# Perceiver blocks on one Trainium2 core: unpadded self-attention keys, void scores from value columns, and weight loads put in another order

## Chip, cores and metric

The kernel runs on 1 core of a Trainium2 chip. The metric is the device time in microseconds (us) of one execution, as the median of several. It is written by hand in engine programs: TensorE (PE), VectorE (DVE), ScalarE (ACT), GpSimd (POOL) and SyncE (SP, which issues every DMA), each with its own instruction stream, tied together by semaphores. All data is 32-bit float.

## What is computed

64 sequences of 64 tokens (width 256) with a context of 256 tokens each pass through six residual steps; each takes the layer norm of x. The first stage of the kernel holds the first two:

```python
# cross attention, 16 heads of 64
xn = layernorm(layernorm(x)) * ln_gamma + ln_beta
q = xn @ w_q;  k, v = split(context @ w_kv)
x = x + (softmax(q k^T / 8) v @ w_out + b_out) * tanh(gate[0])
# self-attention with a void token, 16 heads of 16
q, k, v = split(layernorm(x) @ w_qkv)                # then void_k, void_v are appended as a 65th key
temperature = max(1 + |attention_trace| * temperature_factor, 1)
attn = softmax((q [k; void_k]^T) * 256**-0.5 / temperature)
x = x + (attn [v; void_v]) @ w_out + b_out
```

The second stage is a mixture of experts; the third holds a cross attention with a relative position bias (made from 32 buckets), a self-attention with a selection of keys per row, and a linear layer.

## The kernel before, in words

**First stage (A).** 32 rounds of two sequences (128 token rows). A round is written once per engine as `round_a(r, attend, ahead, context_ahead)`: it attends for round r and at the same time (`ahead`) makes keys, values and queries of the cross attention for round r + 1. TensorE's order is written out by hand: `heads()` (scores, a key fill and transposed probabilities per pair of heads, eight times), then the tuple `steps`. A *fill* is a product into one of two PSUM banks, `left` and `right`; ScalarE's moves empty them (`fill_made`, `fill_moved`), and the argument `back` says how many of the last moves a fill need not wait for. Before the rounds there is a warm-up round, `round_a(-1, False, True, True)`: two transposes of the context, eight `keys(i)` (each in `left`, with `back` 0), eight values, the normalized x and two query fills.

In the self-attention `own_queries_keys()` makes q and k in four tiles of 128 rows each. A tile holds four heads in slots of 32 rows, 16 of them zero, since the weights `wqk_pad` are padded so. `own_values()` makes v, `own_scores()` the 32 x 2 small score products and then four products of q with `void_k` (128 x 16, block diagonal) into `void_ps`; VectorE takes the maximum over both, subtracts it, and ScalarE exponentiates (`own_exp`). ScalarE scales q by `qscale` while it moves it. The values are exchanged between the two halves of the partitions by two DMAs (`cross_values`), which SyncE issues once `own_values` has been moved; `own_outputs()` waits for them.

**Loads.** SyncE's list is in program order. It loads identity, first context and x, the weights of stage A (one counter, `a_weights_loaded`), then the small constants of the last stage (`c_small_loaded`: position bias, head gates, variance), the next context and x, the weights of the last stage (`load_c`), and after a store of the bias row to DRAM 128 loads of shifted bias rows into `rel`. Then comes its loop: load x of round r + 2, exchange the values of round r, load the context of round r + 2, store the result of round r. TensorE begins with the bias row's product, which waits for `c_small_loaded`, and then waits for all of `a_weights_loaded`; VectorE does six small set-up operations and ScalarE two before their warm-up rounds.

**Last stage (C).** Here too rounds overlap; TensorE waits for the weights, for `cb_loaded`, `c_scaled` and `c_setup` before `round_c(-2)`. VectorE does its set-up (scale the linear weights, gates, `restart`) before the normalization of the first x and `round_c(-2)`.

Lines of the profile that matter: L561 (`load`), L617, L622, L653, L659 (SyncE's loads, store and exchange), L914 (context transposes), L901 (`products` of stage A), L947 (scores), L1032 and L1034 (own scores and void scores), L1054 (own outputs), L1550 (ScalarE's moves), L1927 (last set-up operation), L2202 and L2482 (set-up and first normalization of stage C).

## Time and profile before

| | us |
|---|---|
| median of 3 runs | 4072.2 (4069.29 to 4073.89) |
| the profiled execution, its time | 4070.59 |
| its span, first to last instruction | 4068.8 |
| TensorE busy | 3590.0 (88%) |
| VectorE busy | 2365.3 (58%) |
| ScalarE busy | 1720.6 (42%) |

Mean granted clock of TensorE: 0.96 of full speed. Stage A ends at about 2150 us, the last stage starts at about 2538. In the profile PE is the matmul, PEld its weight load, SPq the SyncE queue's DMA issues; a 32-bit product shows as two MATMUL instructions. `L901 PE MATMUL banks<-cT,wkv` reads: line 901, output tile, input tiles; "128*128 128x512" is the shape of the weights and of the output; `x4` the number of instructions merged into the row. What stands in brackets is idle time before the row and what ended it.

### The profile page before, as it was taken

The page shows a single profiled execution, that of the slowest core. Times are in us where ns is not written, and L with a number is a line of the kernel's source. Part 1 is how long each engine was busy: PE and PEld are TensorE (multiplying, and loading weights), DVE is VectorE, ACT ScalarE, POOL GpSimd, SP SyncE. Part 2 cuts the span into 40 slices and gives each one's busy share as a digit, 9 for nine tenths or more (in the row PEclk, how much of TensorE's full clock was granted, in tenths as well). Part 3 has the DMA queues.
Part 4 walks back from the last instruction along what each step waited for, and adds up shares of the span by engine and source line. Part 5 has one row for each costly group of instructions (what it writes and reads, how often), then busy time and mean ns, then how long its engine had stood idle before and what let it go on. Part 6 is the DMA issues. An engine that isn't in the chain of part 4 may idle for free.

```text
span 4068.8 us, 94692 instructions
## 1 busy us (share of the span) xinstructions
PE 3590.0 (88%) x35362; PEld 2421.5 (60%) x35362; DVE 2365.3 (58%) x6829; ACT 1720.6 (42%) x4613; POOL 219.4 (5%) x361
## 2 busy tenths in 40 slices
PE   3899999999999999999987887788888888888885
PEld 1566666666666666666655665556665666566653
DVE  0334344343443434434345555399989989998997
ACT  1334334343343433434332222455555555555552
POOL 0000000000000000000000000000100010001000
PEclk9999999999999999999998999899999999999996
DMA  4100000000000000000004111000000000000000
GB/s 105 28 17 10 18 10 17 17 10 18 10 17 17 10 18 10 17 17 10 17 6 101 35 41 42 24 24 18 19 21 23 18 19 21 23 18 19 21 12 7
DMA packets 118454, 92.22 MB, mean 23 GB/s; under 512 B 36176, under 2 KB 117376, under 8 KB 117632
## 3 DMA queue, kind: packets, MB, share of 16 engines
q1 hardware_dynamic: 118400, 91.50, 8.3%
q8 instruction: 34, 0.56, 0.1%
q14 instruction: 20, 0.16, 0.0%
HBM read 70.47 MB, written 12.60 MB: 20 GB/s over the span
## 4 chain that ended last, share of the span: by engine, by line
issue 88%; POOL 4%; PE 3%; DVE 2%; SPq 1%; ACT 1%; DMA 1%; POOLq 0%; DVEq 0%; ACTq 0%
PE banks L1219 1%; SPq L561 1%; POOL rstd L801 1%; POOL z_barred L843 1%; POOL match_w L835 1%; PE banks L1211 0%; POOL match_w L833 0%; DMA avg_inv<-in_L_attn_variance_ema 0%; POOL rstd L824 0%; POOL rstd L828 0%; PE banks L1128 0%; PE banks L1171 0%; PE banks L1197 0%; POOL b_rstd L817 0%; ACT probs L1746 0%
## 5 line engine op out<-in xcount | busy, mean ns | idle before, releaser
L901 PE MATMUL banks<-cT,wkv 128*128 128x512 f32 x1024 | 509.6, 620 | 10.0 <-ACT kT L1550 4.8
L901 PE MATMUL banks<-wkv,cT 128*128 128x512 f32 x1024 | 479.8, 601 | 16.4 <-ACT v L1550 15.0
L1576 ACT ACTIVATE probs<-banks,neg_max 128x256 f32<-128x256 f32 x512 | 237.3, 470 | 403.4 <-DVE neg_max L1973 403.4
L1550 ACT ACTIVATE v<-banks 128x512 f32<-128x512 f32 x256 | 152.8, 597 | 504.6 <-PE banks L901 504.6
L1980 DVE COPY probsT<-banks 128x512 f32<-128x512 f32 x256 | 177.0, 691 | 294.3 <-PE banks L959 294.3
L1746 ACT ACTIVATE probs<-probs,neg_max 128x256 f32<-128x256 f32 x512 | 253.4, 497 | 161.8 <-DVE neg_max L2250 160.0
L901 PEld LDWEIGHTS banks<-cT,wkv 128*128 128x128 f32 x1024 | 173.9, 189 | 227.7 <-issue 194.6
L901 PEld LDWEIGHTS banks<-wkv,cT 128*128 128x128 f32 x1024 | 182.0, 190 | 183.8 <-issue 154.5
L1973 DVE TENSOR_REDUCE neg_max<-banks 128x2 f32<-128x512 f32 x256 | 174.0, 690 | 150.7 <-PE banks L947 150.7
L1211 PE MATMUL banks<-ident,probs 128*128 128x128 f32 x1024 | 175.0, 311 | 93.6 <-ACT probs2T L1717 81.6
L1211 PEld LDWEIGHTS banks<-ident,probs 128*128 128x128 f32 x1024 | 129.5, 157 | 149.6 <-ACT probs2T L1717 99.9
L959 PEld LDWEIGHTS banks<-ident,probs 128*128 128x128 f32 x1024 | 125.1, 141 | 155.1 <-issue 115.4
L1550 ACT ACTIVATE kT<-banks 128x512 f32<-128x512 f32 x256 | 153.1, 598 | 125.5 <-PE banks L901 104.1
L970 PE MATMUL banks<-v,probsT 128*64 128x64 f32 x4096 | 188.1, 231 | 0.0
L2250 DVE CUSTOM_DVE_ANT_0 probs<-banks,rel 128x256 f32<-128x256 f32 x512 | 186.2, 420 | 0.8 <-issue 0.3
L1717 ACT ACTIVATE probs2T<-banks 128x512 f32<-128x512 f32 x256 | 146.9, 593 | 77.2 <-PE banks L1211 74.9
L970 PEld LDWEIGHTS banks<-v,probsT 128*64 128x64 f32 x4096 | 152.7, 137 | 43.2 <-issue 43.2
L1219 PE MATMUL banks<-ccT,wk 128*128 128x512 f32 x256 | 143.9, 691 | 26.2 <-ACT ccT L1727 23.0
L959 PE MATMUL banks<-ident,probs 128*128 128x128 f32 x1024 | 156.1, 275 | 11.9 <-ACT probs L1576 10.4
L1352 PEld LDWEIGHTS banks<-v,probs2T 128*64 128x64 f32 x4096 | 137.1, 141 | 46.2 <-issue 34.1
L947 PE MATMUL banks<-kT,qT 64*64 64x256 f32 x2048 | 162.7, 399 | 0.5 <-PE banks L914 0.5
L1352 PE MATMUL banks<-v,probs2T 128*64 128x16 f32 x4096 | 149.7, 214 | 2.3 <-ACT probs2T L1717 2.3
(295 smaller groups left out, 6828.3 us busy)
## 6 DMA issues: line engine op xcount, KB each, us to landing
c_in<-in_ctx SPq DMA_DIRECT2D x32, 512.0 KB, 3.9
cc_in<-in_ctx SPq DMA_DIRECT2D x32, 512.0 KB, 3.8
f<-in_L_ffn_f SPq DMA_DIRECT2D x8, 1024.0 KB, 9.2
x_in<-in_x SPq DMA_DIRECT2D x32, 128.0 KB, 2.0
v<-v SPq DMA_DIRECT2D x64, 64.0 KB, 2.0
x_after_a<-x_out SPq DMA_DIRECT2D x32, 128.0 KB, 1.7
xb_in<-x_after_a SPq DMA_DIRECT2D x32, 128.0 KB, 2.0
xnbT<-x_after_a SPq DMA_DIRECT2D x32, 128.0 KB, 2.1
```

What stands on the lines that cost most here:

```text
L901: last = pe.matmul(bank[:, cols], lhs(h), rhs(h), start=h == 0, stop=h == DH - 1)
L959: last = pe.transpose(pT_ps[:, tile(hh * KT + kk)], probs[:, i % 2, hh, tile(kk)], ident[:, :])
L970: last = pe.matmul(o_ps[b * SQ:(b + 1) * SQ, cols], probsT[:, i % 2, hh, kk, b * SQ:(b + 1) * SQ], v[:, b * KT + kk, cols], start=kk == 0, ...
L1211: last = pe.transpose(bank[:, t * P:(t + 1) * P], src[:, (base + t) * P:(base + t + 1) * P], ident[:, :])
L1219: last = pe.matmul(bank[:, cols], lhs(h), rhs(h), start=h == 0, stop=h == DH - 1)
L1352: last = pe.matmul(o2_ps[b * SQ:(b + 1) * SQ, cols], probs2T[:, t % 2, j, kk, b * SQ:(b + 1) * SQ], v2[:, b * KT + kk, cols], start=kk == ...
L1550: act.activation(dst, src, ACT.Copy, **how).then_inc(fill_moved.sem, 1)
L1576: last = act.activation(probs[:, i % 2, hh, :], s_ps[:, i % 2, hh, :], ACT.Exp, bias=neg_max[:, n:n + 1], accum_out=row_sum[:, n:n + 1])
L1746: last = act.activation(probs2[:, t % 2, j, :], probs2[:, t % 2, j, :], ACT.Exp, scale=-1.0, bias=neg_max2[:, t, j:j + 1], accum_out=row_s ...
L1973: dve.tensor_reduce(neg_max[:, 2 * i:2 * i + 2], s_ps[:, i % 2], AX, ALU.max, negate=True).then_inc(max_ready.sem, 1)
L1980: dve.tensor_copy(probsT[:, i % 2].rearrange("p a b c -> p (a b c)"), pT_ps)\
L2250: last = dve.tensor_tensor_reduce(probs2[:, t % 2, j, :], s2_ps[:, j, :], rel[:, J * t + j, :], -1.0, FAR, ALU.add, ALU.min, neg_max2[:, t ...
```

## The change

1. Self-attention keys: `wk1` has two tiles of 128 rows, each with eight heads of 16 rows, two heads per slot of 32; k is made by 4 instead of 8 products, and `k1T` has two tiles. The queries stay padded; the zero half of a query's slot meets the other head's keys.
2. Void scores: `wv1_void = sum over a head of (w_q x void_k) x qscale`, 256 x 16, is computed once in VectorE's set-up, which stands after its warm-up round and has 21 operations: the six of before, six of the same kind on rows of 16, and the eight shown with a last product. `own_values()` makes 16 more columns with it (two products), ScalarE copies them to `void1`, and VectorE reads them from there. The four void products of a round are gone.
3. Front: the first loads are position bias, buckets, gate, identity, context, x, the keys' half of `w_kv`, gamma, beta, the values' half, `w_q`. TensorE's warm-up round starts when the keys' half is there, and waits for the next four ahead of its values. The warm-up round's key fills take `left` and `right` in turn. The other weights of stage A and the set-up are waited for after the warm-up round.
4. The last stage's weights are loaded behind the store of round 0, the bias store and the 128 bias loads behind those of rounds 1 to 3.
5. Last stage: TensorE waits for `c_scaled` and `c_setup`, and VectorE does the set-up, only after `round_c(-2)`. The head gates' maximum and exponential stand at the end of stage A.

```diff
-        wqk_pad = A("wqk_pad", [DH, 2, T, J, HS])
+        wq_pad = A("wq_pad", [DH, T, J, HS])
+        wk1 = A("wk1", [DH, T // 2, J, 2, HD])
...
@@ SyncE
+            load(rel_bias_sb, L1x["rel_bias"])
+            load(bucket_sb, consts["bucket_of_distance"])
+            load(gate0[:, :], L0x["gate"].partition_broadcast(P))
             load(ident[:, :], consts["ident"])
             load_tokens(0)
...
-            load_a(wkv0[:, :, :], halves(L0x["w_kv"]))
-            load_a(wq0[:, :, :], halves(L0x["w_q"]))
...
+            load(wkv0[:, :, 0:INNER], halves(L0x["w_kv"])[:, :, 0:INNER], a_keys_loaded)
+            load(g0[:, :], L0x["ln_gamma"].partition_broadcast(P), a_front_loaded)
+            load(b0[:, :], L0x["ln_beta"].partition_broadcast(P), a_front_loaded)
+            load(wkv0[:, :, INNER:2 * INNER], halves(L0x["w_kv"])[:, :, INNER:2 * INNER], a_front_loaded)
+            load(wq0[:, :, :], halves(L0x["w_q"]), a_front_loaded)
             load_a(bo0[:, :], L0x["b_out"].partition_broadcast(P))
             load_a(wo0[:, :, :], halves(L0x["w_out"]))
+            load_a_context(1)
             sp.wait_ge(a_pads_zeroed, 2)
             for h in range(DH):
...
+                for t in range(T):
+                    tile_of = lambda qk: halves(L0a["w_qkv"])[:, h, qk * D + t * J * HD:qk * D + (t + 1) * J * HD].rearrange("p (j c) -> p j c", c=HD)
+                    load_a(wq_pad[:, h, t, :, HD * (t % 2):HD * (t % 2 + 1)], tile_of(0))
+                    load_a(wk1[:, h, t // 2, :, t % 2, :], tile_of(1))
...
+            for r in range(4):
+                round_a(r)
+                if r == 0:
+                    load_c_weights()
+                else:
+                    if r == 1:
+                        store_rel()
+                    load_rel(range((r - 1) * SQ // 3, r * SQ // 3))
+            with sp.Fori(4, ROUNDS - 2) as r:
+                round_a(r)
@@ TensorE
                 def keys(i):
-                    fill(left, products([(slice(0, 512), lambda h: wkv0[:, h, tile(i)], lambda h: cT[:, h, :])]), 0)
+                    bank = left if attend or i % 2 == 0 else right
+                    fill(bank, products([(slice(0, 512), lambda h: wkv0[:, h, tile(i)], lambda h: cT[:, h, :])]),
+                         0 if attend or i == 0 else 1)
...
+                    products([(tile(t), lambda h, t=t: wq_pad[:, h, t].rearrange("p j c -> p (j c)"),
+                               lambda h: xn1T[:, h, :]) for t in range(T)])(q1_ps).then_inc(q1_made.sem, 1)
+                    products([(tile(u), lambda h, u=u: wk1[:, h, u].rearrange("p j s c -> p (j s c)"),
+                               lambda h: xn1T[:, h, :]) for u in range(T // 2)])(k1_ps).then_inc(k1_made.sem, 1)
...
-                    fill(right, products([(slice(0, D), lambda h: xn1T[:, h, :], lambda h: wv1[:, h, :])]), 1 if ahead else 0)
+                    fill(right, products([(slice(0, D), lambda h: xn1T[:, h, :], lambda h: wv1[:, h, :]),
+                                          (slice(D, D + H), lambda h: xn1T[:, h, :], lambda h: wv1_void[:, h, :])]), 1 if ahead else 0)
...
-                    for t in range(T):
-                        last = pe.matmul(void_ps, q1T[:, t, :], void_k[:, t].rearrange("p j t -> p (j t)"),
-                                         start=t == 0, stop=t == T - 1)
...
+            pe.wait_ge(a_keys_loaded, 16)
+            round_a(-1, False, True, True)
             pe.wait_ge(a_weights_loaded, n_a_weights[0])
-            round_a(-1, False, True, True)
+            pe.wait_ge(a_setup, 4)
             with pe.Fori(0, ROUNDS - 2) as r:
@@ ScalarE, own_values
                     act.wait_ge(fill_made.sem, fill_made.at(r + 1, filled[0]))
+                    act.activation(void1[:, :], right[:, D:D + H], ACT.Copy)
@@ VectorE, own_scores
                     then(dve.tensor_reduce(m1[:, :].rearrange("p (j t) -> p j t", j=J), s1_ps, AX, ALU.max), "own")
-                    then(dve.tensor_tensor(m1[:, :], m1[:, :], void_ps, ALU.max), "own")
-                    dve.tensor_tensor(e1_void, void_ps, m1[:, :], ALU.subtract)
+                    dve.wait_ge(fill_moved.sem, fill_moved.at(r + 1, OWN_VALUES if ahead else -1))
+                    then(dve.tensor_tensor(m1[:, :], m1[:, :], void1[:, :], ALU.max), "own")
+                    dve.tensor_tensor(e1_void, void1[:, :], m1[:, :], ALU.subtract)
@@ VectorE, end of the set-up
+            for h in range(DH):
+                for s in range(2):
+                    dve.wait_ge(setup, steps)
+                    dve.tensor_tensor(void_w[:, :, :, :], wq_pad[:, h].rearrange("p (u s) j c -> p u s j c", s=2)[:, :, s, :, HD * s:HD * (s + 1)],
+                                      void_k[:, :, s, :, :], ALU.mult).then_inc(setup, 1)
+                    dve.wait_ge(setup, steps + 1)
+                    columns = wv1_void[:, h].rearrange("p (j u s) -> p u s j", j=J, s=2)[:, :, s, :]
+                    dve.tensor_reduce(columns, void_w[:, :, :, :], AX, ALU.add).then_inc(setup, 1)
+                    steps += 2
...
+            dve.tensor_tensor(wv1_void[:, :, :].rearrange("p h (j t) -> p h j t", j=J), wv1_void[:, :, :].rearrange("p h (j t) -> p h j t", j=J),
+                              in_order, ALU.mult).then_inc(a_setup, 1)
@@ TensorE, last stage
             pe.wait_ge(c_weights_loaded, n_c_weights[0])
+            round_c(-2, FIRST, ())
             pe.wait_ge(cb_loaded, 48)
             pe.wait_ge(c_scaled, 3)
             pe.wait_ge(c_setup, 3)
-            round_c(-2, FIRST, ())
             round_c(-1, SECOND, (FIRST,))
```

## Rows read from the trace of the kernel before

**Rows 1.** Stretches, columns: from:to, length, each engine's busy us.

```profile
251.00:314.00 63.00, 61.89 (x538) 39.06 (x541) 25.29 (x54) 25.00 (x65) 1.64 (x3) 1.00 0.05 15
2610.00:4068.00 1458.00, 1212.76 (x15076) 887.75 (x15074) 1309.91 (x4503) 790.20 (x2286) 143.65 (x221) 0.93 0.07 19
```

**Rows 2.** Timeline of the start, columns: start us, duration us, engine, operation.

```profile
3.05 0.43 SPq L561 DMA_DIRECT2D wkv<-in_L_xattn_w_kv  x1
...
6.45 17.54 SPq L561 DMA_DIRECT2D wqk_pad<-in_L_attn_w_qkv  x4
...
41.55 2.23 SPq L561 DMA_DIRECT2D avg_inv<-in_L_attn_variance_ema  x1
...
61.47 0.17 DVE L1927 TENSOR_SCALAR qscale<-tfac 128x4 f32<-128x4 f32 x1
...
62.09 1.97 PE L914 MATMUL banks<-ident,c_in 128*128 128x128 f32 x8 [0.52 <-ACT rel L1648]
```

**Rows 3.** DMA issues to 400 us: KB each, median us to landing.

```profile
wkv<-in_L_xattn_w_kv SPq DMA_DIRECT2D x1, 2048.0 KB, 8.3
...
avg_inv<-in_L_attn_variance_ema SPq DMA_DIRECT2D x1, 0.5 KB, 18.7
```

**Rows 4.** Timeline of TensorE in the warm-up round.

```profile
64.74 3.78 PE L901 MATMUL banks<-cT,wkv 128*128 128x512 f32 x4 [0.69 <-ACT cT L1550]
69.21 1.98 PE L901 MATMUL banks<-cT,wkv 128*128 128x512 f32 x4 [0.69 <-ACT kT L1550]
...
87.91 2.41 PE L901 MATMUL banks<-wkv,cT 128*128 128x512 f32 x5 [0.69 <-ACT kT L1550]
```

**Rows 5.** Timeline of the SyncE queue in rounds 0 and 1.

```profile
89.01 84.60 SPq L561 DMA_DIRECT2D rel<-rel_dram  x128
...
174.51 1.16 SPq L659 DMA_DIRECT2D v<-v  x2
...
187.27 0.38 SPq L653 DMA_DIRECT2D x_after_a<-x_out  x1
225.30 0.35 SPq L622 DMA_DIRECT2D x_in<-in_x  x1
234.28 1.12 SPq L659 DMA_DIRECT2D v<-v  x2
...
250.97 0.37 SPq L653 DMA_DIRECT2D x_after_a<-x_out  x1
```

**Rows 6.** Timeline of TensorE in round 0.

```profile
109.25 1.09 PE L947 MATMUL banks<-kT,qT 64*64 64x256 f32 x16 [0.52 <-PE banks L914]
...
177.21 1.91 PE L1054 MATMUL banks<-v,p1T 64*64 64x16 f32 x64 [10.45 <-DMA v<-v]
...
186.01 1.09 PE L947 MATMUL banks<-kT,qT 64*64 64x256 f32 x16
```

**Rows 7.** Timeline of a steady round, around its self-attention.

```profile
290.81 3.73 PE L901 MATMUL banks<-xn1T,wqk_pad 128*128 128x128 f32 x32
...
294.38 1.88 PE L901 MATMUL banks<-wkv,cT 128*128 128x512 f32 x4
...
297.90 1.06 PE L1034 MATMUL banks<-void_k,q1T 128*128 128x16 f32 x8
...
298.81 3.68 PE L901 MATMUL banks<-wkv,cT 128*128 128x512 f32 x8
...
307.75 1.12 PE L1054 MATMUL banks<-v,p1T 64*64 64x16 f32 x64
```

**Rows 8.** Timeline of the start of the last stage.

```profile
2542.94 0.42 ACT L1895 ACTIVATE cx_res<-cx_in 128x256 f32<-128x256 f32 x1 [21.92 <-DMA cx_in<-x_after_b]
2544.68 0.17 DVE L2202 TENSOR_SCALAR head_gate<-head_gate 128x16 f32<-128x16 f32 x1 [7.80 <-DMA cb_bias<-in_L_ffn_bias]
...
2548.66 0.43 DVE L2482 BATCH_NORM_STATS2 stats<-cx_in 128x6 f32<-128x256 f32 x1
...
2550.74 1.08 ACT L1723 ACTIVATE ccT<-banks 128x512 f32<-128x512 f32 x2 [7.38 <-DVE xn L2490]
```

More of the change, by code:

```diff
@@ L535, in perceiver_kernel @@
         q1_ps, k1_ps = banks[:, 4, :], banks[:, 5, :]
-        void_ps = banks[:, 4, 0:H]
         p1T_ps = banks[:, 4:6, :]
@@ L651, in store_a, with store_rel, load_rel @@
+            def store_rel():
+                sp.wait_ge(rel_moved, 1)
+                sp.dma_start(rel_dram, rel_row_sb).then_inc(rel_stored, 16)
+                sp.wait_ge(rel_stored, 16)
+            def load_rel(queries):
+                for q in queries:
+                    for b in range(BPR):
+                        load_c(rel[b * SQ + q:b * SQ + q + 1, :, :],
+                               rel_dram[:, SQ - 1 - q:SQ - 1 - q + SK].rearrange("(a h) s -> a h s", a=1))
             def store_a(r):
@@ L1031, in own_scores @@
                                 toks = slice(b * SQ, (b + 1) * SQ)
-                                pe.matmul(s1_ps[toks, j, t, :], q1T[rows, t, toks], k1T[rows, t, toks], start=True, stop=True)
-                    for t in range(T):
-                        last = pe.matmul(void_ps, q1T[:, t, :], void_k[:, t].rearrange("p j t -> p (j t)"),
-                                         start=t == 0, stop=t == T - 1)
+                                last = pe.matmul(s1_ps[toks, j, t, :], q1T[rows, t, toks], k1T[rows, t // 2, toks],
+                                                 start=True, stop=True)
                     last.then_inc(s1_made.sem, 1)
@@ L1558, in keys @@
                 def keys(i):
-                    move(left, kT[:, i, :])
+                    move(left if attend or i % 2 == 0 else right, kT[:, i, :])
                 def values(i, bank):
@@ new lines, in _ @@
+            dve.wait_ge(setup, 10)
+            dve.tensor_scalar(qscale_row[:, :], tfac_row[:, :], D ** -0.5, None, ALU.mult).then_inc(setup, 1)
+            steps = 11
+            for h in range(DH):
+                for s in range(2):
[6 more added lines that the diff above has]
+                    steps += 2
```

204 lines of the change are left out of this document (103 added, 101 removed).

## The prediction

> **What bounds the kernel now.** I read the busy time by stretch first. In the first stage a steady round keeps TensorE busy for 61.9 of 63 us at its 2.4 GHz level; in the last stage it is VectorE, with 1310 of 1458 us [rows 1]. So in the first stage whatever TensorE no longer does is time, in the last stage it is not. Then the timeline of the start: TensorE's first transposes of the context come at 62.09 us, although that context and the keys' weights were long there. They wait for the slowest of everything that is loaded, the variance constant behind four head-gate loads: issued at 41.55, landed 18.7 us later, at 60.25 [rows 2, 3]. Third, the SyncE queue: it spends 84.6 us on 128 loads of the position bias, so the exchange of the first round's values is issued at 174.51 only, and TensorE, idle for 10.45 us, goes on at 177.21 at half its clock (1.91 us for what takes 1.12 in a steady round) [rows 5, 6, 7]. So there are three places: the front, round 0, and TensorE's work in all 32 rounds.
>
> **Front.** TensorE now waits for four small loads, makes the bias row (about 1.8 us, from the landing at 60.25 to the transposes at 62.09), and starts on half of the first weight matrix. Before it in the queue stand three small loads, identity, context, x: that half is the seventh load, so it is issued at about 4.5 us instead of 3.05, by the 0.49 us between issues (seven from 3.05 to 6.45) [rows 2]. The whole matrix landed at 3.05 + 8.3 = 11.35 us, when 2.82 MB had moved in about 8.3 us, 340 GB/s [rows 2, 3]. Up to its first half it is 1.8 MB, 5.3 us, from about 5 us on: 10.5 us. The bounds are 9.5 (the small loads cost nothing) and 13 (the one-element gate load, 512 bytes in 128 pieces, lands as late as its slow relatives). The context's transposes move from 62.09 to 10.5: 51.6 us.
> The Trainium skill's page "DMA: Bandwidth & Descriptors" (Specifications) puts the fabric's ceiling at 435 GB/s; by an estimate from that the half would land at about 9.3 us and the sum would be 1.2 us lower. The row's 340 GB/s decides here.
> The eight key fills of the warm-up round all go to one bank, so each waits for ScalarE's move of the last: from 64.74 to 87.91, 23.2 us, the first at half clock (3.78 against 1.98 us), then one per 2.67 us [rows 4]. With two banks in turn a fill takes what two of them take in a steady round, 3.68 / 2 = 1.84 us or a bit less [rows 7]. Seven such fills save 7 x 0.85 = 6 us; as a second one may fall under the half clock (up to 1.7 us) I take 5.8, bounds 4 and 6.6. Together **57.4 us**: the loop's first scores, at 109.25 [rows 6], move to 51.9.
> The rest of the weights must be there by then, and VectorE's set-up, which grows from 6 to 21 instructions. The last of those six started at 61.47, seven small ones after 60.25, so 0.2 us each; the wider eight maybe 0.3: 5 us in all. SyncE first waits for the context's transposes, to 12.6 us. Then come 16 loads in 64-byte pieces, the same 8192 pieces as the four that held the queue for 17.54 us [rows 2]; 9 us if the issue sets the pace, 19 if the pieces do. After that 15 loads at 0.49 us and a landing of some 3 us (2.7 for the exchange below): loaded at 32 to 42, set up at 37 to 47. It is covered by the warm-up round with 5 us to spare; were it late, each us would be one of the sum.
>
> **Round 0.** It takes 186.01 - 109.25 = 76.8 us [rows 6], a steady one 250.97 - 187.27 = 63.7 by the stores [rows 5]. The difference, **13.1 us**, is the idle time and the half clock after it. With no bias loads in the queue both go.
> The loads come back behind the stores of rounds 0 to 3. After a store SyncE's next job, the load of x, is due 38 us later (225.30 - 187.27), the exchange 47 us later [rows 5]. Behind store 0 stand 40 loads: about 20 us of issue, and at most 38 if nothing moves on before the slow head-gate loads are through (18.7 us, as before). Behind the next three stand 42 to 44 bias loads at 0.66 us, 29 us, and in the first a store with a wait of 3 us. All fit, so I cost them at nothing; what hides them is the round itself, and the first to be late would be the load of x, which only the next round reads.
>
> **The rounds.** The key products are 16 of 32 instructions that take 294.38 - 290.81 = 3.57 us, 0.112 each; eight go: 0.89 us. The void scores are eight instructions on 128 x 128 weights with 16 columns, 298.81 - 297.90 = 0.91 us, 0.114 each [rows 7]. They go, and four of that very form come in beside the values: 0.46. The balance is 1.35 us per round, **43.2 us** over 32. Nothing else moves onto the path: the key copy gets shorter, the new ScalarE copy of 16 columns (an estimated 0.2 us) stands before the values' copies and VectorE asks for it only after the maximum over all scores; from score to probabilities everything keeps its distance to TensorE's following fills. Bounds for the four new instructions: nothing if their weights load wholly behind other products, 0.23 us each if they cost as much as products of 256 columns (twice the 0.112). That makes 1.8 to 0.9 us per round; I take the row of the same form.
> The Trainium skill's page "TensorE: Matmul & The Clock Gate" (Back-to-back issue gap) gives about 81 ns for a product of 128 columns in a stream with weight loads, where the row here has 112 ns in 32-bit data. An estimate by it: the keys would give 0.65 instead of 0.89 us, and the sum would be 7.7 us higher. The trace decides, as it is this very product.
>
> **Last stage.** Its first x is there at 2542.94, but VectorE does set-up first (its normalization starts at 2548.66), and ScalarE, behind it, is freed at 2550.74 [rows 8]. With the set-up later that is 2545.0: 5.7 us. The set-up from 2544.68 to 2548.66, 4.0 us, then stands between two rounds on VectorE, at a point where TensorE waits for its first half. I take **3.0 us**, bounds 1.7 and 5.7. In the middle stage nothing changes; the 16-element operation moved to the end of the first is hidden by the last store.
>
> **Sum.** 57.4 + 13.1 + 43.2 + 3.0 = 116.7 us. The profiled execution took 4070.6 us (span 4068.8), 1.6 below the median of 4072.2: 3953.9, and I say 3954.
>
> **Rivals.**
> (a) The queue is still too long: the head-gate loads and the 64-byte pieces hold SyncE past 47 us in round 1. For it speaks the 17.54 us for four such loads and the 18.7 us landing [rows 2, 3]; against it, the sum of 38 us. Price: what round 0 pays today, 13 us, once: 3967. Chance 0.12.
> (b) The rounds give less: the new products cost 0.23 us or the freed time turns into a wait for ScalarE's moves (0.5 us per round): 32 x 0.5 = 16, so 3970. For it: TensorE has next to no other idle time that could take up a wait (61.9 of 63 us busy). Against it: the same form is in the trace at 0.114. Chance 0.13.
> (c) The change does not do what it says at the front: the loop waits for the last small weights and the set-up, not for the warm-up round. If the small pieces take twice the upper bound, the set-up ends at 62 instead of 51.9: 10 us, 3964. Chance 0.08.
> (d) The key products' share is less than half of their block: the 3.57 us also hold its start behind the moved x, and the queries keep that. If it is two slots of 0.1 us, the gain is 32 x 0.2 = 6.4 us less, 3960. Against it: TensorE shows no wait ahead of the block, 290.81 to 294.38 without a gap [rows 7]. Chance 0.05. The page named above points the same way.
> (e) Slower than before: the exchange of the values becomes late in every round. Its place: ScalarE's new copy before the values' copies, then SyncE, then 2.7 us from its issue to TensorE's going on (174.51 to 177.21) [rows 5, 6]; TensorE needs it at 307.75. Copied by 298.81, it is there by 301.5: 6.2 us of slack [rows 7]. Each us beyond costs 32 us over the stage, so it decides against the change from 3.7 us of waiting per round, 9.9 us of delay against a new copy of 0.2 us; at 4.2 us it gives 4088. Only what happened once in round 0 speaks for it. Chance 0.02.
> The forecast itself: 0.60, with 3943 to 3964 as its own spread.
>
> **From these to the numbers.** (a) to (d) lie above the forecast, by 6 to 16 us; two of them together, other than the two largest, stay under 3980. Below it lie the low bounds: 1 us at the landing, 1 in the fills, 2.7 in the last stage and up to 14 in the rounds: all together 3935, most of them 3938. The range is 3938 to 3978. A measurement of this kernel can tell about 0.2%, 8 us, from no change; every case but (e) lies far beyond that: faster 0.97, same 0.01, slower 0.02.
>
> **What would show it.** Context transposes at about 10.5 us; key fills 1.8 us apart; first scores of the loop at 52; a first round of 62.4 us with no wait for the exchange, and 62.3 us between all later stores, also in rounds 1 to 3; 24 key and query instructions in 2.7 us; the first keys of the last stage 5 to 6 us sooner after its x than now. Wrong would be stores 63 us apart or more, a TensorE wait for the exchange in round 1, or a VectorE set-up that ends after the warm-up round.

## The result, and the profile after

The changed kernel takes **3953.0 us** (median of four executions, 3948.8 to 3957.2) against 4071.7 us for the kernel before, four executions in turn with it on the same chip: a ratio of 0.9709, interval 0.9692 to 0.9725, so 118.7 us less. The forecast was 3954. The profiled execution is the shortest of the four, 3948.8 us, and stands 121.8 us below the profiled one of before. The terms below are read against that pair.

The page of the kernel after, busy time by engine; then two stretches that answer to [rows 1], a steady round of the first stage and the rounds of the last.

```profile
PE 3539.0 (90%) x34978; PEld 2381.0 (60%) x34978; DVE 2361.5 (60%) x6844; ACT 1723.8 (44%) x4645; POOL 219.1 (6%) x360
```
```profile
240.28:302.49 62.21, 61.13 (x531) 38.18 (x531) 25.46 (x55) 25.10 (x66) 1.65 (x3) 1.00 0.12 26
2490.00:3945.00 1455.00, 1211.89 (x15047) 887.45 (x15045) 1309.16 (x4496) 788.59 (x2283) 144.04 (x221) 0.93 0.07 19
```

TensorE still bounds the first stage and VectorE the last. Nothing else has become a bound.

**Front.** The timeline of TensorE up to the loop's first scores (start, duration, work, idle time before it and what ended it), and of VectorE's set-up, its first and last operation:

```profile
11.59 1.94 PE L937 MATMUL banks<-ident,c_in 128*128 128x128 f32 x8 [4.08 <-DMA wkv<-in_L_xattn_w_kv]
14.22 16.07 PE L924 MATMUL banks<-cT,wkv 128*128 128x512 f32 x32 [0.69 <-ACT cT L1578]
31.07 8.82 PE L924 MATMUL banks<-wkv,cT 128*128 128x512 f32 x20 [0.78 <-ACT kT L1578]
...
53.20 1.09 PE L972 MATMUL banks<-kT,qT 64*64 64x256 f32 x16 [1.34 <-DVE wv_void L2140]
```
```profile
47.44 0.17 DVE L2106 TENSOR_SCALAR qscale<-trace 128x4 f32<-128x4 f32 x1 [22.48 <-DMA tfac<-_attn_temperature_factor]
...
52.52 0.21 DVE L2140 TENSOR_TENSOR wv_void<-wv_void,qscale_row 128x32 f32<-128x32 f32 x1
```

The context's transposes are at 11.59 instead of 62.09, behind the keys' half, and 1.1 us later than forecast. The eight key fills are one merged row of 16.07 us instead of one fill per 2.67 us [rows 4]. The last row shows a wait that was not in the sum, for the set-up: 1.34 us of idle time, where the kernel before has 0.52 at the same place [rows 6]. VectorE stood idle for 22.48 us until the last four-byte load had landed, and began at 47.44 instead of 32 to 42. The view of the DMA issues in the first 60 us (KB each, median us to landing) has the loads it waited for, first in the changed kernel, then in the kernel before (its first 400 us):

```profile
trace<-n_L_attn_attention_trace SPq DMA_DIRECT2D x4, 0.5 KB, 7.6
tfac<-_attn_temperature_factor SPq DMA_DIRECT2D x4, 0.5 KB, 8.3
```
```profile
trace<-n_L_attn_attention_trace SPq DMA_DIRECT2D x4, 0.5 KB, 2.8
tfac<-_attn_temperature_factor SPq DMA_DIRECT2D x4, 0.5 KB, 3.3
```

They are the same eight loads. Before, each pair of them stood behind four small loads of `void_k` and landed in 2.8 and 3.3 us. Now all eight are issued in a row, 0.47 us apart (33.83 to 37.15), and take 5.3 us for the quickest and 10.3 us for the slowest.

**Rounds 0 and 1.** SyncE's queue, which answers to [rows 5]:

```profile
100.23 1.17 SPq L672 DMA_DIRECT2D v<-v  x2
...
115.82 0.35 SPq L666 DMA_DIRECT2D x_after_a<-x_out  x1
...
152.94 0.43 SPq L568 DMA_DIRECT2D drop_below<-const_drop_below  x1
153.82 0.33 SPq L587 DMA_DIRECT2D x_in<-in_x  x1
162.48 1.11 SPq L672 DMA_DIRECT2D v<-v  x2
...
178.06 0.35 SPq L666 DMA_DIRECT2D x_after_a<-x_out  x1
```

The exchange of round 0 is issued at 100.23 instead of 174.51, and TensorE shows no wait for it. Round 0, from its first scores to the next ones at 114.70, takes 61.50 us instead of 76.76. The 40 loads behind the first store last until 153.37, 37.55 us after it. The forecast had about 20, at most 38, and the load of x was due after 38. It goes out at 153.82: on time by 0.45 us.

**A steady round.** TensorE's self-attention in round 2, which answers to [rows 7]:

```profile
218.02 1.95 PE L924 MATMUL banks<-xn1T,wq_pad 128*128 128x128 f32 x16
219.80 1.06 PE L924 MATMUL banks<-xn1T,wk 128*128 128x128 f32 x8
220.70 1.88 PE L924 MATMUL banks<-wkv,cT 128*128 128x512 f32 x4
222.42 1.03 PE L924 MATMUL banks<-wv,xn1T 128*128 128x256 f32 x4
223.28 0.51 PE L924 MATMUL banks<-wv_void,xn1T 128*128 128x16 f32 x4
223.72 0.91 PE L1059 MATMUL banks<-k1T,q1T 32*64 32x64 f32 x64
224.57 3.70 PE L924 MATMUL banks<-wkv,cT 128*128 128x512 f32 x8
```

Queries and keys are 24 instructions in 2.68 us (218.02 to 220.70) instead of 32 in 3.57. From the own values to the next fill there are 2.15 us. The first three stores are 62.2 us apart (115.82, 178.06, 240.28), as are the later ones, where it was 63.67.

**Last stage.** Its start, which answers to [rows 8]. One fence has TensorE, the other VectorE; the first load of the stage is issued at 2418.67, before it was at 2538.66:

```profile
2426.27 6.35 PE L1247 MATMUL banks<-ccT,wk 128*128 128x512 f32 x8 [1.60 <-ACT ccT L1752]
...
2469.90 0.66 PE L1239 MATMUL banks<-ident,xn 128*128 128x128 f32 x2 [2.41 <-DVE wo L2534]
```
```profile
2423.05 0.43 DVE L2512 BATCH_NORM_STATS2 stats<-cx_in 128x6 f32<-128x256 f32 x1 [6.17 <-DMA cx_in<-x_after_b]
```

The normalization starts 4.4 us after the load instead of 10.0 [rows 8], and the first keys after 7.6 instead of 13.2 (2551.87 before). Then the moved set-up, on VectorE from 2467.87 on, appears as a wait: TensorE loses 2.41 us to it at 2469.90. From the first load to the first result the stage needs 136.0 us instead of 141.6. From the first to the last result it needs 1390.2 instead of 1386.4, which was not forecast.

The balance of the profiled pair (the middle stage, from the last store of the first stage to the first load of the last, takes 389.0 to 393.3 us over all executions that were profiled, so its 1.1 is no effect that could be told):

| part | forecast | measured |
|---|---|---|
| front, to the loop's first scores (109.25 to 53.20) | 57.4 | 56.05 |
| round 0 beyond a steady round's gain (15.26 less 1.45) | 13.1 | 13.8 |
| 32 rounds: 30 of 1.45, and the last two 5.3 | 43.2 | 48.9 |
| middle stage | 0 | 1.1 |
| last stage, to its first result | 3.0 | 5.6 |
| last stage, first to last result | 0 | -3.8 |
| sum (121.8 by the two times) | 116.7 | 121.7 |

### The profile page after: what moved, and what is told of

Read it like the earlier page. It is cut to its first block, busy times and chain, and to the rows that moved or that the text cites. A ratio compares the mean times of both kernels' runs of the same rounds, so it can differ in the third digit from the quotient of the medians.

```text
span 3947.0 us, 93963 instructions
## 1 busy us (share of the span) xinstructions
PE 3539.0 (90%) x34978; PEld 2381.0 (60%) x34978; DVE 2361.5 (60%) x6844; ACT 1723.8 (44%) x4645; POOL 219.1 (6%) x360
## 4 chain that ended last, share of the span: by engine, by line
issue 89%; POOL 4%; PE 4%; DVE 2%; ACT 1%; DMA 0%; POOLq 0%; SPq 0%; DVEq 0%; ACTq 0%
PE banks L1247 1%; POOL rstd L824 1%; POOL z_barred L866 1%; POOL match_w L858 1%; PE banks L1239 1%; POOL match_w L856 0%; POOL rstd L847 0%; PE banks L1156 0%; POOL rstd L851 0%; PE banks L1199 0%; PE banks L1225 0%; POOL b_rstd L840 0%; DMA wq<-in_L_xattn_w_q 0%; ACT probs L1775 0%; PE banks L1380 0%
## 5 line engine op out<-in xcount | busy, mean ns | idle before, releaser
L1247 PE MATMUL banks<-ccT,wk 128*128 128x512 f32 x256 | 143.7, 691 | 24.6 <-ACT ccT L1756 23.0
```

The lines of the kernel that those rows point to most:

```text
L1247: last = pe.matmul(bank[:, cols], lhs(h), rhs(h), start=h == 0, stop=h == DH - 1)
```

## The experiments

The theory after the result: each part acts where the prediction had put it. Open were the size of the keys and void products by themselves, what the queue would do without the new place of the loads, why the set-up was late, and where the 3.8 us of the last stage come from. The first four were measured together, three rounds each against the kernel before (median 4070.9).

**1. The keys alone**, in the kernel before.

```diff
-        wqk_pad = A("wqk_pad", [DH, 2, T, J, HS])
+        wq_pad = A("wq_pad", [DH, T, J, HS])
+        wk1 = A("wk1", [DH, T // 2, J, 2, HD])
...
-                                pe.matmul(s1_ps[toks, j, t, :], q1T[rows, t, toks], k1T[rows, t, toks], start=True, stop=True)
+                                pe.matmul(s1_ps[toks, j, t, :], q1T[rows, t, toks], k1T[rows, t // 2, toks], start=True, stop=True)
```

> The kernel before with the unpadded keys alone (two key tiles of 128 rows, half-size key copy), everything else as before. Theory: eight product instructions of 128 columns fewer per round at 0.112 us, 0.89 us per round, 28.5 us in all: about 4043 us; 62.8 us between steady stores. Rival (weight loads set the pace, 0.081 us per instruction): 20.7 us, 4051, 63.0 us between stores. Front, round 0's wait for the exchange (10 us) and the last stage as before.

Measured: 4044.65 us (ratio 0.9939, 0.9917 to 0.9961). The stores are 62.78 us apart, 0.89 less than before. TensorE in a steady round:

```profile
226.97 1.95 PE L903 MATMUL banks<-xn1T,wq_pad 128*128 128x128 f32 x16
228.75 1.06 PE L903 MATMUL banks<-xn1T,wk 128*128 128x128 f32 x8
229.65 1.88 PE L903 MATMUL banks<-wkv,cT 128*128 128x512 f32 x4
```

The keys' eight instructions take 0.90 us (228.75 to 229.65), the queries' sixteen 1.78: 0.112 each, and the queries keep no share of the time. Rival (d) of the prediction falls. The transposes came 1.8 us later here, since 16 loads are issued in the place of 4: 32 x 0.89 = 28.5 us less 1.8 is 26.7, and the medians are 26.3 apart. The profiled execution is the shortest of its four (4041.85), so tenths of a microsecond can't be told from the medians.

**2. Void scores as products of the queries again**, all else as changed.

```diff
-                    fill(right, products([(slice(0, D), lambda h: xn1T[:, h, :], lambda h: wv1[:, h, :]),
-                                          (slice(D, D + H), lambda h: xn1T[:, h, :], lambda h: wv1_void[:, h, :])]), 1 if ahead else 0)
+                    fill(right, products([(slice(0, D), lambda h: xn1T[:, h, :], lambda h: wv1[:, h, :])]), 1 if ahead else 0)
...
+                    for t in range(T):
+                        last = pe.matmul(void_ps, q1T[:, t, :], void_k[:, t].rearrange("p j t -> p (j t)"),
+                                         start=t == 0, stop=t == T - 1)
```

> The changed kernel with the void scores as four products of q with a block-diagonal tile again, no void columns, no ScalarE copy of them, and the set-up back at six operations. Theory: what replaces them saves 0.56 us per round by the trace (2.71 us from own values to the next fill before, 2.15 after), so 32 x 0.56 = 18 us slower than the changed kernel, less 1.3 us at the loop's start, where TensorE no longer waits for the set-up: 3970, 62.8 us between stores. Rival, the prediction's own 0.46 us: 62.7 us between stores, 3966.

Measured: 3970.1 us (ratio 0.9748, 0.9729 to 0.9767), stores 62.8 apart (62.78 in most rounds), 0.56 more than in the changed kernel. TensorE in a steady round:

```profile
222.15 1.03 PE L919 MATMUL banks<-wv,xn1T 128*128 128x256 f32 x4
223.10 0.91 PE L1053 MATMUL banks<-k1T,q1T 32*64 32x64 f32 x64
223.95 1.06 PE L1056 MATMUL banks<-void_k,q1T 128*128 128x16 f32 x8
224.86 3.68 PE L919 MATMUL banks<-wkv,cT 128*128 128x512 f32 x8
```

The reader is to compare starts. The void block costs 224.86 - 223.95 = 0.91 us, as forecast. The four new instructions move the scores from 0.95 us after the own values' start to 1.30 (223.72 - 222.42), 0.35 us or 0.09 each, not 0.114. So the balance is 0.91 - 0.35 = 0.56. With a set-up of six operations the loop's first scores are at 51.80, without a wait.

**3. The last stage's loads ahead of the loop again.**

```diff
-            for r in range(4):
-                round_a(r)
-                if r == 0:
-                    load_c_weights()
-                else:
-                    if r == 1:
-                        store_rel()
-                    load_rel(range((r - 1) * SQ // 3, r * SQ // 3))
-            with sp.Fori(4, ROUNDS - 2) as r:
+            load_c_weights()
+            store_rel()
+            load_rel(range(SQ))
+            with sp.Fori(0, ROUNDS - 2) as r:
```

> The changed kernel with the last stage's weights, the bias store and the 128 bias loads all issued ahead of SyncE's round loop again, in the order of before. Theory: the exchange of round 0 waits for the queue again; the list (40 loads, then 128 at 0.63 us) starts at 38 us and ends about 150 us, where the exchange is due at 100: round 0 is some 50 us longer, about 4003. Rival: the queue moves as before and only 13 us come back, 3966. A third, that the order of these loads is not what round 0 lost its time to: no change, 3953.

Measured: 4016.75 us (ratio 0.9865, 0.9845 to 0.9884), 64 us more than the changed kernel. SyncE's queue and TensorE in round 0:

```profile
82.34 81.98 SPq L568 DMA_DIRECT2D rel<-rel_dram  x128
...
165.22 1.16 SPq L672 DMA_DIRECT2D v<-v  x2
```
```profile
167.91 1.91 PE L1074 MATMUL banks<-v,p1T 64*64 64x16 f32 x64 [58.31 <-DMA v<-v]
```

This is the same wait as in [rows 6], 58.31 us instead of 10.45. The queue still issues the exchange at 165, and a front that is 56 us shorter only makes TensorE arrive earlier to wait. Round 0 takes 122.2 us, 60.7 more. The expectation of 50 had the list end at about 150 us and left out the half clock behind the wait; it ended at 164.3, since the 40 loads ahead of the bias loads alone took 41.6 us (38.37 to 79.96). So the front's gain and the queue's new order are one gain: without the second, the first is all but lost.

**4. The last stage's set-up early again.** The block of VectorE's set-up moves back ahead of its first normalization, and TensorE's three waits ahead of `round_c(-2)`:

```diff
-            round_c(-2, FIRST, ())
             pe.wait_ge(cb_loaded, 48)
             pe.wait_ge(c_scaled, 3)
             pe.wait_ge(c_setup, 3)
+            round_c(-2, FIRST, ())
```

> The changed kernel with VectorE's set-up of the last stage ahead of its first normalization again, and TensorE's waits for it ahead of its first round. Theory: the last stage's first result comes 5.6 us later after the stage's first load (141.6 instead of 136.0 us), and from first to last result the stage takes 1386 to 1392 us in either kernel, by where the half-clock stretches of TensorE fall in its rounds; the time is 3953 + 5.6 = 3959, give or take 4. Rival: the late set-up is what makes the rounds of this stage 3.8 us longer; then first to last result goes back to 1386.4 and the time is about 3955.

Measured: 3958.8 us (ratio 0.9717, 0.9695 to 0.974). The interval overlaps that of the changed kernel, so the medians alone prove no loss. Two marks of the trace bear on it: the first result comes 139.2 us after the first load instead of 136.0 (134.2 in experiment 10), and first to last result is 1397.2 us, longer and not shorter. The late set-up is not what made the rounds longer.

The next three were measured together; the kernel before had a median of 4068.8 us.

**5. One bank for the warm-up round's keys.**

```diff
-                    bank = left if attend or i % 2 == 0 else right
-                    fill(bank, products([(slice(0, 512), lambda h: wkv0[:, h, tile(i)], lambda h: cT[:, h, :])]),
-                         0 if attend or i == 0 else 1)
+                    fill(left, products([(slice(0, 512), lambda h: wkv0[:, h, tile(i)], lambda h: cT[:, h, :])]), 0)
```

> The changed kernel with all key fills of the warm-up round in one bank again, each waiting for ScalarE's move of the last. Theory: from the context's transposes to the first values the warm-up round takes 25.8 us again instead of 19.5, so 6.3 us more; the set-up (done at about 53) is then hidden, which gives 1.3 us back: the loop's first scores come at about 58 instead of 53.2. Rival: the transfers set the front, not the fills, and the loop's start stays at 53.

Measured: first scores at 57.84, with no wait for the set-up; 3954.5 us in one execution, stores 62.22 apart. From transposes to first values it takes 25.9 us (10.53 to 36.42), where the changed kernel takes 19.5 (11.59 to 31.07). So two banks save 6.4 us of fills in this pair. In all nine executions with two banks the stretch takes 18.9 to 20.5 us, which makes it 5.4 to 7.0. In the changed kernel 4.6 of them show at the first scores, as its transposes came 1.1 us later and it waits for the set-up; against experiment 8, which has neither, it is 6.3 (51.51).

**6. The small loads ahead of the 64-byte pieces**, a move of SyncE's lines from `void_k` to `tfac` to behind `load_a_context(1)`. `void_v` stays where it was, behind the pieces:

```diff
             load_a_context(1)
+            load_a(void_k[:, :, :, :, :].rearrange("p u s j c -> p (u s j c)"),
+                   L0a["void_k"].rearrange("a h b c -> (a h b c)").partition_broadcast(P))
+            for dst, src in ((trace_row, L0a["attention_trace"]), (tfac_row, L0a["temperature_factor"])):
...
+            for j in range(J):
+                for dst, src in ((trace, L0a["attention_trace"]), (tfac, L0a["temperature_factor"])):
...
             sp.wait_ge(a_pads_zeroed, 2)
```

> The changed kernel with the small loads of the set-up (void_k, the two rows, the eight scattered loads of trace and temperature) ahead of the 16 loads in 64-byte pieces instead of behind everything. Theory: those eight land one after the other, 1.3 us each on an otherwise idle queue, and the last is what the set-up waits for (47.4); in front of the others they land while the bulk does, all weights are there at about 38, the set-up ends by 44, and TensorE's wait for it of 1.3 us goes: first scores at 51.9. Rival: the pieces are slow wherever they stand, they delay the 16 loads behind them by the same time, and the set-up still ends at about 52.7.

Measured: 3950.0 us in one execution. The set-up starts at 46.14, and TensorE still waits:

```profile
46.14 0.17 DVE L2105 TENSOR_SCALAR qscale<-trace 128x4 f32<-128x4 f32 x1 [20.93 <-DMA void_v<-in_L_attn_void_v]
```
```profile
51.91 1.09 PE L971 MATMUL banks<-kT,qT 64*64 64x256 f32 x16 [1.73 <-DVE wv_void L2139]
```

The first row names another load than before. The eight four-byte loads, now issued at 19.90 to 23.22, took their 5.4 to 9.3 us again and had all landed by 32.5. The last of all is now the broadcast of `void_v`, issued at 41.42 instead of 31.93: the pieces ahead of it are issued from 23.69 to 40.36 instead of from 17.00 to 30.32. So the start of the set-up moved from 47.44 to 46.14 only. The order of the loads is not the cure as long as one counter waits for all of them. That part of the theory fell, and the rival holds as far as the loads behind the pieces come later.

**7. TensorE filled in the last stage.** Nine and four products of the identity, into a bank that is free, ahead of two waits of a round. They add work and no result.

```diff
+                def keep_busy(name, products):
+                    wait(*free(name))
+                    for _ in range(products):
+                        pe.matmul(c_banks[C_SLOT[name]][:, 0:P], ident[:, :], ident[:, :], start=True, stop=True)
...
+                    if (t, half) == (0, 1):
+                        keep_busy("p2", 9)
...
+                    keep_busy("own_rows", 4)
```

> The changed kernel with idle time of TensorE in the last stage's rounds filled with products of the identity into a bank that is free by then: nine before the second transposed probabilities (2.0 of an idle 2.7 us), four before the self-attention's rows (0.9 of 1.1 us). They compute nothing. Theory: the long rounds of that stage (45.8 to 46.3 instead of 44.6 us, about every second one) come from stretches at half clock that follow the idle time; without them all rounds are 44.6 us, first to last result takes about 1375 instead of 1386 to 1398 us, and the time is about 3938. Rival: the half clock has another cause, or the added products delay the path themselves; then rounds are 44.6 or more and the time is 3953 or above.

Measured: 3981.0 us (ratio 0.9776, 0.9759 to 0.9792), 28 us more than the changed kernel. No round takes 44.6 us; they alternate between 45.3 and 46.9. The two stretches are two successive rounds:

```profile
2706.20:2751.48 45.28, 41.12 (x513) 31.33 (x511) 41.41 (x145) 25.66 (x76) 4.55 (x7) 0.96 0.07 20
2751.48:2798.35 46.87, 42.73 (x513) 32.74 (x511) 41.51 (x145) 25.68 (x76) 4.56 (x7) 0.93 0.06 20
```

The clock is not at full in either of them, so the fillers did not keep it up. What they moved is the place of the half clock in the round: from here on a round has it at 28.5 to 32.0 us from its start, the next at 27.6 to 34.5, and so on in turn. In the timeline of the first of these rounds, 29.5 us from its start:

```profile
2735.73 1.97 PE L1239 MATMUL banks<-ident,e 128*128 128x128 f32 x8
```

A part of the 28 us can be the fillers' own time: behind the second ones TensorE goes on without the 1.1 us of idle time that stood there. This run does not separate the two. The trace of the changed kernel shows what the place costs without fillers. Six successive rounds of its last stage, from result to result:

```profile
2554.72:2600.97 46.25, 39.59 (x485) 29.55 (x484) 41.49 (x144) 25.53 (x75) 4.55 (x7) 0.93 0.07 20
2600.97:2647.27 46.30, 40.04 (x487) 29.71 (x487) 41.43 (x145) 25.77 (x76) 4.55 (x7) 0.93 0.07 20
2647.27:2691.88 44.61, 36.64 (x487) 27.10 (x485) 41.41 (x145) 25.45 (x76) 4.56 (x7) 1.00 0.07 21
2691.88:2736.49 44.61, 38.36 (x487) 27.94 (x485) 41.41 (x145) 25.56 (x76) 4.55 (x7) 0.96 0.08 21
2736.49:2781.09 44.60, 38.35 (x487) 27.82 (x485) 41.40 (x145) 25.56 (x76) 4.56 (x7) 0.96 0.07 21
2781.09:2826.85 45.76, 39.44 (x485) 28.95 (x484) 41.28 (x143) 25.32 (x75) 4.57 (x7) 0.93 0.07 20
```

The fourth and fifth have a clock of 0.96 and lose nothing against the third with 1.00. TensorE's timeline shows where in the round its rows take twice their time; three of them, from the first, the second and the fourth round:

```profile
2585.28 2.01 PE L1239 MATMUL banks<-ident,e 128*128 128x128 f32 x8
...
2636.88 1.92 PE L1239 MATMUL banks<-ident,probs 128*128 128x128 f32 x8
...
2712.73 2.99 PE L1247 MATMUL banks<-ccT,wk 128*128 128x512 f32 x4
```

At 19 to 23 us from the round's start (2712.73) the half clock is free. At 27 to 34 (2585.28) the round takes 46.25 us. The second round has it at 18 to 22 and at 35.5 to 39 (2636.88) and takes 46.30; the sixth has it at 19 to 22.6 and at 36 to 39.7 and takes 45.76. The same places go with the same lengths in every looped round of this execution and of the kernel before. This reading was formed on the traces. No run moves the half clock alone; experiments 9 and 10 test one thing that follows from it, that the length of the stage is not fixed by its program.

The last three have one execution each, beside one of the kernel before (4071.3 us).

**8. The set-up split.** The operations for the void columns go first; the eight four-byte loads get a counter of their own, which only the six narrow operations wait for.

```diff
-                    load_a(dst[HS * j:HS * j + HS, :],
-                           src.rearrange("(t j) a b -> j (t a b)", j=J)[j].partition_broadcast(HS),
+                    load(dst[HS * j:HS * j + HS, :],
+                           src.rearrange("(t j) a b -> j (t a b)", j=J)[j].partition_broadcast(HS), a_cells_loaded,
...
+            dve.wait_ge(a_cells_loaded, 16 * 2 * J)
+            dve.tensor_scalar(qscale[:, :], trace[:, :], -1.0, None, ALU.mult).then_inc(setup, 1)
```

> The changed kernel with the set-up's part for the void columns ahead, and a counter of its own for the eight loads of four-byte elements, which only the six narrow operations wait for. Theory (the 1.34 us that TensorE waits before the loop's first scores come from the order: all 21 operations stand behind the last of these loads): the 15 operations for the void columns start at 37 to 43 us, when their own loads are there; the narrow six start when the last four-byte load lands, at 46.1 to 47.5, and end 1.2 us later, ahead of the warm-up round's end; no wait of TensorE for the set-up, first scores at 50.8 to 51.9 instead of 53.2. Rival (the set-up is late because everything behind the 16 loads in 64-byte pieces is late): the 15 operations start at 46 or later and TensorE still waits 1 us or more.

Measured: 3951.2 us. VectorE's first operation for the void columns (the last of them is at 43.98) and the first narrow one; then TensorE's first scores:

```profile
40.05 0.17 DVE L2107 TENSOR_SCALAR qscale_row<-trace_row 128x16 f32<-128x16 f32 x1 [14.95 <-DMA tfac_row<-_attn_temperature_factor]
...
47.55 0.17 DVE L2133 TENSOR_SCALAR qscale<-trace 128x4 f32<-128x4 f32 x1 [3.36 <-DMA tfac<-_attn_temperature_factor]
```
```profile
51.51 1.09 PE L973 MATMUL banks<-kT,qT 64*64 64x256 f32 x16 [0.62 <-PE banks L938]
```

The wait for the set-up is gone, first scores at 51.51. The 0.62 us of idle time that are left have another cause and stand in experiment 5 too, so of the 1.34 us in the changed kernel some 0.7 were the set-up's. All other loads were there 7.5 us ahead of the four-byte ones, so in this order the eight alone made the set-up late. Its whole time cannot be told from the changed kernel's: 1.7 us at the front is less than what differs between executions.

**9. The last stage moved in time**: 80 products of the identity ahead of TensorE's part of it.

```diff
             pe.wait_ge(c_weights_loaded, n_c_weights[0])
+            for _ in range(80):
+                pe.matmul(c_banks[C_SLOT["p2"]][:, 0:P], ident[:, :], ident[:, :], start=True, stop=True)
             round_c(-2, FIRST, ())
```

> The changed kernel with 80 products of the identity ahead of TensorE's work in the last stage (an estimated 20 us at 0.25 each, from the nine products that took 2.27 us in the run with filling products); what is computed stays the same. Theory (the length of the last stage between its first and its last result depends on where the half-clock stretches fall in the rounds, not on what is in them): the first result comes up to 20 us later, less what VectorE's and ScalarE's own preparations cover, and the distance from first to last result is another one than 1390.2, somewhere from 1386 to 1398, with rounds of 44.6 and 45.8 to 46.3 in another order. Rival (the distance goes with the program: 1386.4 for the old front of the stage, 1390 and above for the new one): 1390.2 within 0.3 us with the same order of round lengths.

**10. The changed kernel once more**, with nothing edited.

> The changed kernel itself once more. Theory (position of the half-clock stretches, which a given program meets differently in each execution, since the landings of the loads differ by tenths of a microsecond): first to last result of the last stage differs from 1390.2 by 1 us or more, while the first stage's stores stay 62.2 us apart and the front agrees within 1 us. Rival (a property of the program): 1390.2 within 0.3 us again.

Measured: 3960.8 us for 9 and 3953.1 for 10. The results of the last stage in 9, then in 10 (columns: count, duration in ns, first and last start):

```profile
L780 SPq DMA_DIRECT2D out<-cx_out x32: 338/362/368, 2570.1 to 3956.9; - x32
```
```profile
L780 SPq DMA_DIRECT2D out<-cx_out x32: 338/362/1252, 2554.9 to 3949.2; - x32
```

With 18.1 us of extra work ahead of it (the row of the 80 products), the stage takes 1386.8 us from first to last result, 3.4 less than in the changed kernel. The same program a second time takes 1394.3, 4.1 more than the first time; it begins with six rounds of 46.2 us, where the first had two. Both rivals fall. All profiled kernels together, in us, but for experiment 7, whose fillers add work to each round:

| kernel | set-up | first load to first result | first to last result |
|---|---|---|---|
| before | early | 141.6 | 1386.4 |
| 1, keys alone | early | 139.8 | 1386.5 |
| 4, set-up early | early | 139.2 | 1397.2 |
| changed | late | 136.0 | 1390.2 |
| 2, void products | late | 138.2 | 1398.3 |
| 3, loads ahead | late | 134.1 | 1393.9 |
| 5, one bank | late | 134.2 | 1393.8 |
| 6, small loads early | late | 134.2 | 1393.8 |
| 8, set-up split | late | 134.2 | 1393.8 |
| 10, changed again | late | 134.2 | 1394.3 |
| 9, moved | late | (146.2, with the 18.1) | 1386.8 |

The right-hand column does not go with the set-up (1397.2 with an early one), and one program has two values in it. Whether nothing of it goes with the change stays open: the two kernels with the old loads and front have 1386.4 and 1386.5, and of those with the new only the one moved in time is below 1390. The column before it does go with the set-up: 139.2 to 141.6 early, 134.1 to 138.2 late.

## Why the prediction was right, and where it was off

- **Front, 57.4 forecast, 56.05 measured.** Three terms make the difference: the landing (1.1 us less than forecast), the fills (0.5 more) and the wait for the set-up (0.8 less, as 1.34 us of idle time stand where 0.52 stood). The landing was well placed all the same: transposes at 10.44 to 11.02 in the nine other executions with this front, 11.59 in the profiled one of the changed kernel, where 10.5 was said. The fills: 5.8 forecast, 6.4 in experiment 5.
  What failed is the step "a landing of some 3 us" for the last loads, and with it "covered by the warm-up round with 5 us to spare"; of the prediction's own signs of being wrong, the set-up that ends after the warm-up round (52.73 against 51.86) came true. Three microseconds is what these loads took before (2.8 and 3.3). The step left out that the change takes the `void_k` loads from between them, so that eight stand in a row and the last lands 10 us after its issue; in experiment 2, which puts the `void_k` loads back, they land in 2.8 and 3.3 again (and the set-up starts at 46.86 all the same, as the last of them is then issued at 43.4 only). The 18.7 us of a 0.5 KB load behind four slow ones [rows 3] had been a hint.
  So the wait is the one of rival (c), but not by its condition: the 16 loads in 64-byte pieces took 13.3 us (17.00 to 30.32), within the 9 to 19 of the forecast. Experiment 8 shows the eight loads as its whole cause in this order. The wait is 1.34 to 2.80 us in the seven executions that have it.
  The Trainium skill's page "DMA: Bandwidth & Descriptors" (Specifications) has 435 GB/s as the ceiling, which an estimate turned into 9.3 us for the half's landing. The traces are slower than this estimate: no kernel here starts before 10.4 us.
- **Round 0, 13.1 forecast, 13.8 measured**, and shown by experiment 3 to hang on the new place of the loads alone. The loads behind store 0 took 37.55 us instead of about 20. The bound of 38 held, the estimate did not: it counted issues at 0.5 us, while three of those behind the head gates' loads took 3.6 to 4.8 us each (122.04 to 135.65). Rival (a) was 0.45 us away from delaying x, and 9 us away from delaying the exchange.
- **The rounds, 43.2 forecast, 48.9 measured.** The keys are exact: 0.89 us, by experiment 1. The void scores were mis-sized: the new instructions take 0.35 us, not 0.46, so the balance is 0.56 (experiment 2) and a round gains 1.45 instead of 1.35. That is 3 us over the stage. The rest is in the last two rounds, 5.3 us instead of 2.7: 1.1 in the last but one, 4.25 in the last. The queries and keys of the last round, before and after:

```profile
2124.56 6.49 PE L901 MATMUL banks<-xn1T,wqk_pad 128*128 128x128 f32 x32 [0.47 <-ACT xn1T L1588]
```
```profile
2008.34 3.68 PE L924 MATMUL banks<-xn1T,wq_pad 128*128 128x128 f32 x16 [0.47 <-ACT xn1T L1616]
```

  TensorE is at half its clock there, and up to the own values the block takes 4.40 us instead of 6.33, a gain of 1.93 where a steady round has 0.89. But 1.6 us of the 4.25 lie ahead of this block, where the change takes nothing away, and they are not there when the changed kernel runs a second time (0.2). The last round takes 45.6 to 49.2 us over the executions with the new front, so its gain in this pair is in part luck. Rivals (b) and (d) are refuted, (e) shows no trace.
  The Trainium skill's page "TensorE: Matmul & The Clock Gate" (Back-to-back issue gap), with about 81 ns for a product of 128 columns, would have given 0.65 us per round for the keys. Experiment 1 has 0.89 for eight such instructions in 32-bit data, so the row of the trace was the one to take.
- **Last stage, 3.0 forecast.** By the first keys after the load it is 5.6 us (13.2 to 7.6), of which the late set-up takes back 2.41 at 2469.90: 3.2, the forecast's own steps. At the first result it shows as 5.6, and over all kernels of the table as 1 to 7.5. Where the half clock falls goes with such differences in the rounds; for this stretch it was not tried separately.
- **What was not in the sum at all** is the length of the last stage's rounds, -3.8 us in this pair. The same program had 1390.2 and 1394.3, so a difference of this size arises between executions, and experiment 4 clears the late set-up. That the change has no part in it is not shown, as every kernel with the old loads and front is at 1386.4 or 1386.5.

The terms that were too low (rounds 5.7, last stage 2.6, round 0 0.7, middle 1.1) and those too high (front 1.35, and the unforecast 3.8) leave 5 us in the profiled pair, and the difference of the medians is 2 us above the forecast. The close hit of 3953.0 against 3954 is in part that cancellation.

## What to carry to other kernels

A shorter front is only worth what the next thing in the queue allows: look for the wait that the old front hid, since here the front without the new order of loads would have given back 64 us. Let an engine wait by separate counters for slow tiny loads and for the others. Price a load neither by its bytes nor by how soon the same load landed elsewhere, but by what stands right in front of it in the queue. Where two engines alternate as the bound, read a few rounds side by side before putting a few us down to an edit, as the same program can differ by that much.

## What the runs showed of the hardware

- A 0.5 KB load of four-byte elements lands in 2.8 or 3.3 us (medians) where two of them stand between other small loads (the kernel before, experiment 2), and in 5.3 to 10.3 us where eight are issued in a row 0.47 us apart (the changed kernel), early in the queue as well as late (5.4 to 9.3 in experiment 6). Loads of 8 to 128 KB issued just before took 3.6 to 4.6.
- In the last stage TensorE drops to its 1.2 GHz level once or twice in most rounds, and what the round loses goes with the place: nothing at 19 to 23 us from its start, 0.4 to 0.6 where the drop lasts from 17.5 to 24.6, 1.65 at 27 to 34, 1.2 to 1.7 where a second drop at 35.5 to 39.7 follows one at 18 to 23. From first to last result the stage so varies from 1386.4 to 1398.3 us over the table's eleven executions. Filling two of TensorE's idle times did not keep the clock up and moved the drop to 28 to 34 us; 28 us were lost, of which the fillers' own share was not told apart.
- Why the drop settles in one order of rounds or another, and what would hold it at the free place, stays open.
